# Biases and the edge-sum term of a graph network's dense products moved into TensorE's accumulation

## The chip, the cores and the metric

The kernel runs on one core of a Trainium2 chip. The metric is the device time of one execution in microseconds, from the first to the last instruction of the program with the little around it. In the texts PE is TensorE (PEld its weight loads), DVE is VectorE, ACT ScalarE, POOL GpSimd, and SP the engine that issues most transfers.

## The reference

Four graph layers over 3125 nodes of 64 features and 100,000 edges, each on a normalised input and added to x:

```python
h = jnp.maximum(_layernorm(x, axis=-1), 0.0)
x = x + L0(h, ...)   # attention; then gelu(concat(out, h) @ W1.T + b1) @ W2.T + b2
h = jnp.maximum(_layernorm(x, axis=-1), 0.0)
x = x + L1(h, ...)   # twice: z = concat(h, nbr_x, nbr_r); h = relu(z @ W + b)
h = jnp.maximum(_layernorm(x, axis=-1), 0.0)
x = x + L2(h, ...)   # (concat(h, mean(h[src]) - h)) @ W.T + b, where a node has an edge
h = jnp.maximum(_layernorm(x, axis=-1), 0.0)
x = x + L3(h, ...)   # attention; x1; then relu(x1 @ W1 + b1) @ W2 + b2; norms
```

`nbr_x` is the mean over a node's incoming edges of h at the source, `nbr_r` the mean of the edges' own attributes. `nbr_r` depends on neither layer's result, so the same values enter both rounds of L1, each time with the last 64 rows of that round's W.

## The kernel before, in words

Nodes lie in 25 chunks of 128, one chunk's 64 features side by side in SBUF tiles of 128 x 1600 (`X`, `Hn`, `XC`, `acc_n`). The program goes through these stages: sorting of the edges and tables (to about 1300 us), the first attention over 54 blocks of gathered rows (to about 3540), its merging, three message rounds r = 0, 1, 2 (the two of L1 and the one of L2, 3675 to 4325), the last attention (to about 5700) and its tail.

Every engine has its own instruction list written out by hand, with semaphores between them; order within an engine is the order of the code. What matters here are the dense steps, all made of three helpers on PE:

- `transposes(src, K)`, L1852: seven groups of up to four chunks are transposed into PSUM (`pt`, or `pw` for one call); ACT copies each group out (`transposed`, L836) before the group after next may start.
- `product(parts, width)`, L1863: for each of 25 chunks one matmul (128 columns of weights, which are the transposed nodes, and 64 moving columns, the layer's matrix) into `acc`. With more than one part the matmuls of a chunk accumulate. It raises `lin` once, at the end.
- `hidden`, L1872: the wide layer of the two feed-forward steps.

`product` is called for two early products of `nbr_r` (parts W1b[0] and W1b[1], 64 rows), once at the end of L0 (64 rows), once in each message round (128 rows: CAT holds h and the neighbours' mean), for the last attention's scores (`Asd`), and at the very end (`F2`, 128 rows).

The two early products stand on PE ahead of the merging of the first attention's results (`L2019` to `L2023`). DVE takes each out of PSUM and adds a bias (L1611 and L1615, into the tiles `NBW`); between them it adds L0's output bias to X (L1613). In the same stretch POOL issues 50 indirect gathers (L810) of the merged rows `E0`, and DVE waits for all of them (`aeg`).

In a message round DVE first copies Hn into the left half of CAT (L1648), then collects sums out of PSUM (L1654, L1667), reduces them (L1670), scales (L1671) and, for r = 2, subtracts Hn. PE transposes CAT and multiplies. DVE adds `NBW[r]` or the bias (L1676), takes the maximum with 0 (L1678, L1682) or multiplies by `hasin` (L1684), and goes on to the norm (L984 to L995) and the split into three bf16 parts (L1639 to L1642) for which PE's next round waits (`tsrc`). In the tail, DVE adds the bias of the last product to Hn beside PE (L1834) and then the product (L1836).

`bias` is a tile of 128 partitions x 5 x 64, filled by five DMAs that repeat one row on all partitions. `ones` is 128 x 128 ones.

Of the kernel before, what the change touches and what calls it, by code (L numbers as in the profile page):

```python
# [22 lines left out]
P = 128  # L23
# [65 lines left out]
def build(nc, t, out):  # L89
# [3 lines left out]
    with ctx:  # L93
# [163 lines left out]
        NBW = [OHXf[:, k * NC * D:(k + 1) * NC * D].rearrange("p (c d) -> p c d", d=D) for k in (2, 3)]  # L257
# [51 lines left out]
        bias = sb("bias", [P, 5, D])  # L309
# [199 lines left out]
        def _(sp):  # L509
# [21 lines left out]
            for k, name in enumerate(("L0_gnn_b2", "L1_gnn_b1", "L1_gnn_b2", "L2_gnn_b", "L3_gnn_b2")):  # L531
                sp.dma_start(bias[:, k, :], t[name].unsqueeze(0).to_broadcast([P, D])).then_inc(S["wts"], 16)
# [299 lines left out]
        def _(act):  # L832
# [3 lines left out]
            def transposed(K, dst=None, frm=pt):  # L836
                for b in range(-(-NC // 4)):
# [3 lines left out]
                    A.copy((T if dst is None else dst)[0:K, b * 512:b * 512 + m], frm[0:K, bank:bank + m]).then_inc(S["tc"], 1)  # L841
# [44 lines left out]
            def exponentials(x, bufs, done=0):  # L886

                for k, buf in enumerate(bufs):
                    act.wait_ge(S[x + "cx"], done + k + 1)
# [33 lines left out]
            exponentials("a", [CX0[1], CX0[2], FC0])  # L923
            transposed(D, NRT, pw)
            exponentials("a", [FX0], 3)
# [3 lines left out]
            transposed(2 * D)  # L929
            transposed(2 * D)  # L930
# [33 lines left out]
        def _(v):  # L964
# [641 lines left out]

            def bias_of(k):

                return bias[:, k, :].unsqueeze(1).to_broadcast([P, NC, D])
# [25 lines left out]
            v.wait_ge(S["lin"], 5)  # L1635
# [11 lines left out]
            for r in range(3):  # L1647
                link(V.tensor_copy(CAT[:, :, 0:D], Hn[:]))  # L1648

# [19 lines left out]
                v.wait_ge(S["cadd"], (r + 1) * ADDS)  # L1669
                link(V.tensor_reduce(XC, SUM3.rearrange("p (c k d) -> p c d k", k=3, d=D), AX, ALU.add))  # L1670
# [4 lines left out]
                v.wait_ge(S["lin"], 6 + r)  # L1675
# [165 lines left out]
        def _(pe):  # L1841
# [178 lines left out]
            for k in range(2):  # L2020
                if k:
                    pe.wait_ge(S["act"], 3)
# [112 lines left out]
```

## Time and profile before

| what | value |
|---|---|
| median of 3 runs | 5780.24 us (5774.08, 5782.4, 5780.24) |
| the profiled execution's own time | 5774.08 us |
| its span | 5772.3 us |
| busy: PE, PEld | 2521.4 us (44%), 1701.5 us (29%) |
| busy: DVE, ACT, POOL | 4013.4 (70%), 1264.9 (22%), 3584.2 us (62%) |
| mean granted TensorE clock | 0.615 |

Busy shares are averages over stages with different limits. In the page's row of slices POOL is at 7 tenths in slices 2 to 24 and about so again from slice 31, and at 0 in slices 26 to 30, the message rounds; there PE and DVE take turns. The clock is a share of 2.4 GHz, 0.50 being 1.2 GHz. An f32 matmul leaves two records on PE and two on PEld (25 matmuls are x50); an f32 transpose leaves one.

### The profile page before, as it was taken

What the parts mean: (1) busy time and instruction counts of PE and PEld (TensorE: products, weight loads), DVE (VectorE), ACT (ScalarE), POOL (GpSimd) and SP (SyncE); (2) the same over time, 40 slices, a digit from 0 to 9 for tenths busy, and PEclk for the clock granted to TensorE, in tenths of its full rate; (3) what the DMA queues carried; (4) which work ended last, traced back from release to release, by engine and by line L of the source; (5) the groups of instructions that cost most, each with busy time, mean ns of one, the idle gap of its engine ahead of it and who ended that gap; (6) DMA issues with size and microseconds to landing.
All of it is one profiled execution on the core that took longest, in us unless ns stands there. A gap on an engine that the chain in (4) does not pass through costs nothing.

```text
span 5772.3 us, 53048 instructions
## 1 busy us (share of the span) xinstructions
PE 2521.4 (44%) x13082; PEld 1701.5 (29%) x13083; DVE 4013.4 (70%) x6988; ACT 1264.9 (22%) x4424; POOL 3584.2 (62%) x3760
## 2 busy tenths in 40 slices
PE   1795101102221233333333344567662677777745
PEld 0570100001221233232332344445541232332314
DVE  9778888887874778787777785242332676767656
ACT  0000000000000111111111111000002777777741
POOL 2777777777777777777777774000006777777730
PEclk6555555555555555555555555768776888888876
DMA  6212111212222233333333331436531232232220
GB/s 241 57 54 57 50 54 49 75 36 54 56 60 67 64 86 78 80 78 80 86 77 80 78 96 42 159 108 214 161 115 26 74 91 76 83 84 83 83 88 24
DMA packets 392338, 476.76 MB, mean 83 GB/s; under 512 B 216403, under 2 KB 252309, under 8 KB 384966
## 3 DMA queue, kind: packets, MB, share of 16 engines
q1 hardware_dynamic: 136550, 279.94, 14.8%
q0 software_dynamic: 114832, 133.36, 11.3%
q10 hardware_dynamic: 140752, 61.28, 3.8%
q8 instruction: 63, 1.03, 0.1%
q14 instruction: 141, 1.16, 0.1%
HBM read 295.04 MB, written 179.24 MB: 82 GB/s over the span
## 4 chain that ended last, share of the span: by engine, by line
POOL 53%; issue 21%; DVE 11%; PE 8%; DMA 6%; ACT 0%; POOLq 0%; DVEq 0%; ACTq 0%; SPq 0%
POOL arena L780 38%; POOL rec_dram L737 11%; PE acc L2057 4%; DMA oh<-mt_dram 2%; DVE OHX L1475 2%; PE acc L2041 1%; DMA V<-in_edge_attr_dram 1%; DMA rec_dram<-V,rowst 1%; POOL own_dram L757 1%; POOL arena L810 1%; DVE arena L1667 1%; POOL pdum L730 1%; PE acc L1869 1%; DVE oh L1485 1%; DVE arena L1497 1%
## 5 line engine op out<-in xcount | busy, mean ns | idle before, releaser
L780 POOL DMA_INDIRECT arena<-tab_dram,jst x2592 | 2519.7, 972 | 778.0 <-issue 776.2
L737 POOL DMA_INDIRECT rec_dram<-V,rowst x784 | 836.2, 1067 | 231.9 <-issue 223.7
L730 POOL TENSOR_TENSOR pdum<-pdum 128x1 f32<-128x1 f32 x197 | 53.3, 270 | 990.0 <-DVE arena L1695 737.8
L1995 PE MATMUL pw<-OHX 128*128 128x128 bf16 x1632 | 208.5, 308 | 801.1 <-DVE OHX L1475 799.8
L2003 PE MATMUL acc<-arena,oh 128*128 128x64 f32 x1952 | 415.3, 411 | 252.9 <-DVE oh L1485 252.9
L2003 PEld LDWEIGHTS acc<-arena,oh 128*128 128x128 f32 x1952 | 405.5, 321 | 267.0 <-issue 267.0
L948 ACT ACTIVATE arena<-arena,ew 128x64 f32<-128x64 f32 x1728 | 417.8, 333 | 32.2 <-PE acc L2076 32.2
L948 ACT ACTIVATE OHX<-arena,ew 128x64 f32<-128x64 f32 x1728 | 417.7, 333 | 2.5
L2076 PE MATMUL acc<-OHX,ident 128*128 128x512 f32 x432 | 252.5, 750 | 371.9 <-ACT OHX L948 371.9
L1995 PEld LDWEIGHTS pw<-OHX 128*128 128x128 bf16 x1632 | 155.2, 139 | 852.1 <-DVE OHX L1475 852.1
L1497 DVE TENSOR_TENSOR arena<-arena,pt 128x1024 f32<-128x1024 f32 x108 | 131.8, 1221 | 385.8 <-DMA arena<-tab_dram,jst 383.7
L2057 PE MATMUL acc<-V,oh 128*128 x1440 | 233.9, 321 | 106.8 <-DVE arena L1667 91.1
L1667 DVE TENSOR_TENSOR arena<-arena,acc 128x192 f32 x360 | 127.6, 354 | 214.0 <-PE acc L2057 207.8
L900 ACT ACTIVATE arena<-dc 128x476 f32<-128x476 f32 x54 | 57.2, 1060 | 962.5 <-DVE dc L1466 962.5
L1942 PE MATMUL acc<-ident,oh 128*128 128x128 f32 x224 | 55.1, 427 | 487.7 <-DVE vdum L1275 487.7
L870 ACT COPY V<-arena 128x8 f32 (+1 forms) x98 | 20.1, 205 | 1122.8 <-DMA rec_dram<-V,rowst 1050.6
L2076 PEld LDWEIGHTS acc<-OHX,ident 128*128 128x128 f32 x432 | 103.2, 247 | 520.5 <-issue 520.5
L1475 DVE TENSOR_TENSOR OHX<-pt,OHX 128x2048 bf16<-128x2048 bf16 x204 | 249.5, 1223 | 5.9
L1263 DVE TENSOR_TENSOR oh<-oh 128x256 f32<-128x256 f32 x528 | 227.8, 431 | 24.6
L1098 DVE TENSOR_TENSOR OHX<-pt,arena 128x364 bf16<-128x364 bf16 x336 | 178.8, 532 | 64.2 <-PE pt L1918 18.5
L1525 DVE TENSOR_REDUCE pt<-V 128x272 f32<-128x1088 f32 x108 | 220.2, 2039 | 3.7
L2041 PE MATMUL acc<-V,oh 128*128 128x192 bf16 x1875 | 174.7, 251 | 92.4 <-DMA oh<-mt_dram 52.3
(539 smaller groups left out, 6045.2 us busy)
## 6 DMA issues: line engine op xcount, KB each, us to landing
oh<-mt_dram SPq DMA_DIRECT2D x90, 512.0 KB, 3.7
arena<-tab_dram,jst POOLq DMA_INDIRECT x2592, 2.5
arena<-rec_dram SPq DMA_DIRECT2D x122, 288.0 KB, 3.6
mt_dram<-oh ACTq DMA_DIRECT2D x272, 128.0 KB, 1.8
oh<-mt_dram SPq DMA_DIRECT2D x75, 416.0 KB, 3.9
oh<-mt_dram SPq DMA_DIRECT2D x75, 384.0 KB, 3.9
rows_dram<-V SPq DMA_DIRECT2D x27, 1056.0 KB, 4.0
rows_dram<-arena SPq DMA_DIRECT2D x27, 1056.0 KB, 4.3
```

The lines of the kernel that those rows point to most:

```text
L737: gp.indirect_dma_start(rec[:, :], bass.IndirectOffsetOnAxis(ap=rowst[:, q, k:k + 1], axis=0), recst[:, q, k, :], None).then_inc(S[f"scat{ ...
L780: gp.indirect_dma_start(hd.G[:, a.r, j, :], None, table[:, :], row_of(jst[:, a.r, j:j + 1])).then_inc(S[f"{x}g{a.r}"], 16)
L948: last = A.activation(V3r[vslot[f]][:, (k * H3 + h) * D:(k * H3 + h + 1) * D], G3[:, a.r, t, 0:D], ACT.Copy, scale=ew[:, a.q, t * H3 + h:t ...
L1263: V.tensor_tensor(o[r], a[r], b[r], op).then_inc(S["v"], 1)
L1475: V.tensor_tensor(paired(mones[c.slot].rearrange("p o t n -> p (o t) n")), iota_pairs(2 * GT, P), SD[:, bass.ds(c.u * (4 * GT), 4 * GT)].r ...
L1497: st(V.tensor_tensor(wv.rearrange("p (f k d) -> p f k d", k=RK, d=D), Ga[:, hf * 16:hf * 16 + 16, 0:D].rearrange("p (f k) d -> p f k d", k ...
L1525: ins = V.tensor_reduce(part.rearrange("p (x f) -> p f x", f=RB), V0[:, :, 2 * k:2 * k + 2].rearrange("p (f k) h e -> p f (h e) k", k=RK), ...
L1995: last = nc.tensor.matmul(unit_bank(c.slot)[:, k // 2 * P:(k // 2 + 1) * P], mones[c.slot][:, 0, k, :], mones[c.slot][:, 1, k, :], start=k ...
L2003: last = nc.tensor.matmul(o, roh[:, c.q, k, :], RG[:, c.r, k, 0:D], start=False, stop=True, skip_group_check=True)
L2041: last = nc.tensor.matmul(group_sum(a.t // 2), mring[:, a.t % 4, k, :], hsp[:, j * (3 * D):(j + 1) * (3 * D)], start=j == 0, stop=j == NC ...
L2057: last = nc.tensor.matmul(group_sum(g), mring[:, slot, g * 4 + k, :], hsp[:, bass.ds(rows[g * 4 + k] * (3 * D), 3 * D)], start=k == 0, sto ...
L2076: last = nc.tensor.matmul(row_bank(2 * f + k // RK), ident[:], V3r[vslot[f]][:, k * 512:(k + 1) * 512], start=k % RK == 0, stop=k % RK == ...
```

## The change

Three things move:

1. The early transposes and products of `nbr_r` and DVE's two adds behind them are gone. The transposes stand in round 0 behind those of CAT, into `pt`, and ACT's copies with them. In rounds 0 and 1 each chunk gets a second matmul, 64 rows of `nbr_r` with W1b[r], accumulated onto the first.
2. Five biases are no longer added by DVE. Each chunk of five products gets one more matmul of one row: `ones[0:1, :]` as weights, `bias[:, k, :]` moving. `bias` has one partition.
3. DVE's copy of Hn into CAT stands behind the collected sums instead of ahead of them.

```diff
-        bias = sb("bias", [P, 5, D])
+        bias = sb("bias", [1, 5, D])
...
-                sp.dma_start(bias[:, k, :], t[name].unsqueeze(0).to_broadcast([P, D])).then_inc(S["wts"], 16)
+                sp.dma_start(bias[:, k, :], t[name].unsqueeze(0)).then_inc(S["wts"], 16)
...
-            exponentials("a", [CX0[1], CX0[2], FC0])
-            transposed(D, NRT, pw)
-            exponentials("a", [FX0], 3)
+            exponentials("a", [CX0[1], CX0[2], FC0, FX0])
             transposed(2 * D)
             ff_up(0, ACT.Gelu, D, b1c0)
             sqrt_()
             transposed(2 * D)
+            transposed(D, NRT)
...
-            v.wait_ge(S["lin"], 3)
-            V.tensor_tensor(NBW[0], acc_n, bias_of(1), ALU.add).then_inc(S["act"], 1)
-            v.wait_ge(S["act"], 3)
-            link(V.tensor_tensor(X[:], X[:], bias_of(0), ALU.add))
-            v.wait_ge(S["lin"], 4)
-            link(V.tensor_tensor(NBW[1], acc_n, bias_of(2), ALU.add))
...
-                link(V.tensor_copy(CAT[:, :, 0:D], Hn[:]))
...
                 v.wait_ge(S["cadd"], (r + 1) * ADDS)
+                link(V.tensor_copy(CAT[:, :, 0:D], Hn[:]))
...
-                link(V.tensor_tensor(XC, acc_n, NBW[r] if r < 2 else bias_of(3), ALU.add))
                 if r == 0:
-                    link(V.tensor_scalar(Hn[:], XC, 0.0, None, ALU.max))
+                    link(V.tensor_scalar(Hn[:], acc_n, 0.0, None, ALU.max))
...
-            link(V.tensor_tensor(XC, Hn[:], bias_of(4), ALU.add))
...
-            def product(parts, width):
+            def product(parts, width, bk=None):
...
-                        last = nc.tensor.matmul(o, TL[0:K, c * P:(c + 1) * P], R, start=n == 0, stop=n == len(parts) - 1)
+                        last = nc.tensor.matmul(o, TL[0:K, c * P:(c + 1) * P], R, start=n == 0, stop=n == len(parts) - 1 and bk is None)
+                    if bk is not None:
+                        last = nc.tensor.matmul(o, ones[0:1, :], bias[:, bk, :], start=False, stop=True)
...
-            transposes(nbr_r[:], D, pw)
-            for k in range(2):
-                if k:
-                    pe.wait_ge(S["act"], 3)
-                product([(NRT, D, W1b[:, k, :])], D)
...
-            product([(T2, D, WT[0:D, 3, :])], D)
+            product([(T2, D, WT[0:D, 3, :])], D, 0)
...
-                product([(T, 2 * D, W1a[:, r, :] if r < 2 else WT[:, 4, :])], D)
+                if r == 0:
+                    transposes(nbr_r[:], D)
+                if r < 2:
+                    product([(T, 2 * D, W1a[:, r, :]), (NRT, D, W1b[:, r, :])], D, 1 + r)
+                else:
+                    product([(T, 2 * D, WT[:, 4, :])], D, 3)
...
-            product([(T2, 2 * D, F2[:])], D)
+            product([(T2, 2 * D, F2[:])], D, 4)
```

PE between the first attention and the merging, before (`pw` and `pt` are PSUM, `OHX` holds the transposed `nbr_r`, `arena` holds CAT):

```order
L2017 MATMUL pt<-ident,V 128x68
L1859 MATMUL pw<-ident,nbr_r 64x128 [waits s_tc]
L1859 MATMUL pw<-ident,nbr_r 64x128 x3
...
L1869 MATMUL acc<-W1b,OHX 128x64 [waits s_tc]
L1869 MATMUL acc<-W1b,OHX 128x64 x24
L1869 MATMUL acc<-W1b,OHX 128x64 [waits s_tc,s_act]
L1869 MATMUL acc<-W1b,OHX 128x64 x24
L1859 MATMUL pt<-ident,arena 128x128 [waits s_tc,s_ev]
```

The same place in the changed kernel, and the first dense product behind it:

```order
L2004 MATMUL pt<-ident,V 128x68
L1844 MATMUL pt<-ident,arena 128x128 [waits s_tc,s_ev]
...
L1865 MATMUL pw<-arena,WT 64x400 [waits s_upc] x6
L1854 MATMUL acc<-WT,arena 128x64 [waits s_tc,s_upc]
L1856 MATMUL acc<-bias,ones 128x64
L1854 MATMUL acc<-WT,arena 128x64
L1856 MATMUL acc<-bias,ones 128x64
```

The early block is gone, and each of the product's 25 matmuls is followed by one of the bias. PE at the end of round 0, before:

```order
L1859 MATMUL pt<-ident,arena 128x128 x3
L1859 MATMUL pt<-ident,arena 128x128 [waits s_tc]
L1869 MATMUL acc<-W1a,arena 128x64 [waits s_tc]
L1869 MATMUL acc<-W1a,arena 128x64 x24
L2041 MATMUL acc<-V,oh 128x192 [waits s_cadd,s_ml0,s_tsrc]
```

And now:

```order
L1844 MATMUL pt<-ident,nbr_r 64x128 x3
L1844 MATMUL pt<-ident,nbr_r 64x128 [waits s_tc]
L1854 MATMUL acc<-W1a,arena 128x64 [waits s_tc]
L1854 MATMUL acc<-W1b,OHX 128x64
L1856 MATMUL acc<-bias,ones 128x64
L1854 MATMUL acc<-W1a,arena 128x64
```

The transposes of `nbr_r` moved here, and three kinds of matmul alternate, of 128, 64 and 1 rows. DVE at the end of round 0, before:

```order
L1670 TENSOR_REDUCE arena<-arena 128x1600 [waits s_cadd]
L1671 TENSOR_TENSOR arena<-arena,invdeg 128x25x64 [waits s_v]
L1674 MEMSET vdum 1x1 [waits s_v]
L1676 TENSOR_TENSOR arena<-acc,OHX 128x1600 [waits s_lin]
L1678 TENSOR_SCALAR Hn<-arena 128x1600 [waits s_v]
```

And now:

```order
L1656 COPY arena<-Hn 128x25x64 [waits s_cadd]
L1657 TENSOR_REDUCE arena<-arena 128x1600 [waits s_v]
L1658 TENSOR_TENSOR arena<-arena,invdeg 128x25x64 [waits s_v]
L1661 MEMSET vdum 1x1 [waits s_v]
L1664 TENSOR_SCALAR Hn<-acc 128x1600 [waits s_lin]
```

The copy came from the start of the round to its end, and two instructions behind the product became one.

## Rows read from the trace of the kernel before

**Rows 1.** The page, the chain that ended last: shares of the span by engine
```profile
POOL 53%; issue 21%; DVE 11%; PE 8%; DMA 6%; ACT 0%; POOLq 0%; DVEq 0%; ACTq 0%; SPq 0%
```

**Rows 2.** Chain of waits in order: start us, us, what; ends of three layers
```profile
3618.26 2.94 DMA arena<-rows_dram,rend_u
...
3634.09 3.76 PE pt L1859 x16
...
3647.28 7.27 PE acc L1869 x50
...
4090.13 5.81 PE acc L1869 x50
...
4095.96 1.84 DVE arena L1676
...
4097.82 1.00 DVE arena L1682
...
5737.33 10.94 PE acc L1869 x50
```

**Rows 3.** Timeline: start us, us, engine line op out<-in xcount [idle before]; early block
```profile
3547.31 5.49 PE L1859 MATMUL pw<-ident,nbr_r 128*64 128x128 f32 x25
...
3564.14 10.92 PE L1869 MATMUL acc<-W1b,OHX 64*128 64x64 f32 x50 [1.92 <-DVE OHX L1611]
...
3563.01 0.94 POOL L810 DMA_INDIRECT arena<-rows_dram,rend_u  x1 [0.30 <-issue]
3564.12 1.83 DVE L1613 TENSOR_TENSOR X<-X,bias 128x1600 f32<-128x1600 f32 x1
...
3564.25 2.51 POOL L810 DMA_INDIRECT arena<-rows_dram,rend_u  x1 [0.30 <-issue]
```

**Rows 4.** Timeline, start of the first message layer
```profile
3675.08 1.81 DVE L1648 COPY arena<-Hn 128x1600 f32<-128x1600 f32 x1
...
3678.79 1.44 PE L2041 MATMUL acc<-V,oh 128*128 128x192 bf16 x8 [24.26 <-DMA oh<-mt_dram]
```

**Rows 5.** Groups by shape on DVE: busy us, mean ns | idle before
```profile
L1548 DVE COPY nbr_r<-acc 128x1600 f32<-128x1600 f32 x1 | 1.8, 1824 | 0.0
```

**Rows 6.** Timeline, ahead of the last product
```profile
5721.19 1.82 DVE L1834 TENSOR_TENSOR arena<-Hn,bias 128x1600 f32<-128x1600 f32 x1
```

**Rows 7.** Stretches: us, PE busy (x records), PEclk, DMA share, GB/s
```profile
3647.28:3654.50 7.22, 7.22 (x50) 0.78 0.00 0
3651.00:3652.00 1.00, 1.00 (x9) 0.67 0.00 0
3875.60:3881.50 5.90, 5.79 (x50) 1.00 0.01 3
5737.30:5748.30 11.00, 10.93 (x50) 0.50 0.01 1
```

**Rows 8.** Timeline of PE's weight loads where the stationary tile changes
```profile
53.15 0.50 PEld L1902 LDWEIGHTS pw<-cnt,tri 128*128 128x128 f32 x2
53.70 0.50 PEld L1903 LDWEIGHTS pw<-tri,OHX 25*128 25x128 f32 x2
...
1318.48 0.50 PEld L1971 LDWEIGHTS acc<-zrow 1*128 1x128 f32 x2 [0.33 <-issue]
...
5583.43 0.23 PEld L2084 LDWEIGHTS acc<-ident,OHX 128*128 128x128 f32 x1
5583.64 0.13 PEld L2085 LDWEIGHTS acc<-ident,OHX 128*8 128x8 f32 x1
...
5598.25 0.18 PEld L2090 LDWEIGHTS pt<-ident,OHX 8*128 8x128 f32 x1 [0.33 <-issue]
```

**Rows 9.** One line's PE records: min/median/max ns, first and last start
```profile
L1902 PE MATMUL pw<-cnt,tri x2: 388/398/408, 53.1 to 53.4; 128*128 128x25 f32 x2
...
L1869 PE MATMUL acc<-W1a,arena x50: 275/275/323, 3875.6 to 3881.1; 128*128 128x64 f32 x50
...
L1869 PE MATMUL acc<-F,arena x50: 421/421/472, 5737.3 to 5747.8; 128*128 128x64 f32 x50
```

More of the change, by code:

```diff
@@ L256, in build @@
         NRT = OHXf[0:D, 0:2 * NC * D]
-        NBW = [OHXf[:, k * NC * D:(k + 1) * NC * D].rearrange("p (c d) -> p c d", d=D) for k in (2, 3)]
         SUM3 = area(0, 3)
@@ L834, in _, with transposed @@
             ntc, nln = [0], [0]
-            def transposed(K, dst=None, frm=pt):
+            def transposed(K, dst=None):
                 for b in range(-(-NC // 4)):
@@ L840, in transposed @@
                     bank = (ntc[0] % 2) * 512
-                    A.copy((T if dst is None else dst)[0:K, b * 512:b * 512 + m], frm[0:K, bank:bank + m]).then_inc(S["tc"], 1)
+                    A.copy((T if dst is None else dst)[0:K, b * 512:b * 512 + m], pt[0:K, bank:bank + m]).then_inc(S["tc"], 1)
                     ntc[0] += 1
@@ L884, in _, with exponentials @@
                 act.wait_ge(S[f"scat{q}"], SG * 16 * GT)
-            def exponentials(x, bufs, done=0):
+            def exponentials(x, bufs):
                 for k, buf in enumerate(bufs):
-                    act.wait_ge(S[x + "cx"], done + k + 1)
+                    act.wait_ge(S[x + "cx"], k + 1)
                     A.activation(buf, buf, ACT.Exp).then_inc(S[x + "cb"], 1)
@@ L1681, in _ @@
                 if r == 1:
-                    link(V.tensor_scalar(XC, XC, 0.0, None, ALU.max))
+                    link(V.tensor_scalar(XC, acc_n, 0.0, None, ALU.max))
                 else:
-                    link(V.tensor_tensor(XC, XC, hasin[:].unsqueeze(2).to_broadcast([P, NC, D]), ALU.mult))
+                    link(V.tensor_tensor(XC, acc_n, hasin[:].unsqueeze(2).to_broadcast([P, NC, D]), ALU.mult))
                 link(V.tensor_tensor(X[:], X[:], XC, ALU.add))
@@ L1833, in _ @@
             V.memset(vdum[:, 0:1], 0.0).then_inc(S["ev"], 1)
-            link(V.tensor_tensor(XC, Hn[:], bias_of(4), ALU.add))
-            v.wait_ge(S["lin"], 10)
-            link(V.tensor_tensor(Hn[:], XC, acc_n, ALU.add))
+            v.wait_ge(S["lin"], 8)
+            link(V.tensor_tensor(Hn[:], Hn[:], acc_n, ALU.add))
             norm(Hn[:], Hn[:], 3, 4)
@@ L1850, in _, with transposes @@
             ntp, nln, nup = [0], [0], [0]
-            def transposes(src, K, into=pt):
+            def transposes(src, K):
                 for b in range(-(-NC // 4)):
@@ L1858, in transposes @@
                     for j in range(min(4, NC - 4 * b)):
-                        last = nc.tensor.transpose(into[0:K, bank + j * P:bank + (j + 1) * P], src[:, 4 * b + j, :], ident[:])
+                        last = nc.tensor.transpose(pt[0:K, bank + j * P:bank + (j + 1) * P], src[:, 4 * b + j, :], ident[:])
                     last.then_inc(S["tp"], 1)
                     ntp[0] += 1
-            def product(parts, width):
+            def product(parts, width, bk=None):
                 pe.wait_ge(S["tc"], ntp[0])
```

8 lines of the change are left out of this document (3 added, 5 removed).

## The prediction

> **What bounds the kernel now.** I read the page's chain of waits first. POOL carries 53% of it, and the rest passes from engine to engine [rows 1]. So an instruction matters only where its engine is the one waited for, and the next view is the chain in order of time, around the lines that the diff touches. From 3618 to 4354 us POOL has nothing to do and the chain runs in single file: last gather landed, transposes on PE (3634.09), product (3647.28), DVE's add; at the end of every layer again a product (4090.13), then DVE (4095.96, 4097.82); and at the very end the last product (5737.33) [rows 2]. Nothing lies beside a product there. Whatever is added to one reaches the end of the program in full.
>
> The early block that the change removes is the opposite case. Seven groups of transposes and two products run on PE from 3547.31 to 3575 [rows 3], while the chain goes through POOL's 50 gathers, whose last lands at 3621 [rows 2]. PE then sits idle until 3634. Removing that block gives nothing on PE, ACT, or for DVE's two sums out of PSUM.
>
> **One thing in the block is on the path.** The gathers take 0.94 us each, but the one issued at 3564.25 took 2.51, and beside it DVE ran L1613, an add with both inputs in SBUF (3564.12). The gather at 3563.01, beside L1611, whose one input is PSUM, took 0.94 [rows 3]. L1613 goes, so I take 2.51 - 0.94 = 1.6 us off. Bounds: 0 and 1.6.
>
> **What a bias matmul costs.** 125 are added: 25 in each of five products. An f32 matmul here is two passes. A warm product of 25 takes 5.79 us at clock 1.00, a cold one 10.93 at 0.50 [rows 7]: 0.231 and 0.437 us each, or 0.116 and 0.219 a pass. A bias row has as many weight columns (128) and moving columns (64) as its neighbour, so without anything else it costs the same 0.231 to 0.437. The new thing is alternation: full-height (128 rows) or 64-row matmuls stand next to one-row ones. Where the tile's height changes in the trace, the next weight load starts late. PEld waits 0.33 us with nothing to wait for at 1318.48 (128 rows to 1) and at 5598.25 (128 to 8), and no such gap stands between 5583.43 and 5583.64, where the height stays and only the columns change [rows 8]. The clean price is the matmul that has such a change on each side, L1902: from its load at 53.15 to the next matmul's at 53.70 are 0.55 us, cold, for 25 columns [rows 8], where two passes without a change need 0.437. With 64 columns a pass lasts 417 to 421 ns instead of 398 [rows 9], so I take 0.57 for every matmul in an alternating product, the old ones included. Warm, a pass is modelled at 275 ns rather than 417, and the second starts 0.10 sooner: 0.57 - 0.14 - 0.10 = 0.33. Bounds for one matmul: 0.231 (warm, no drain) and 0.60.
>
> The Trainium skill, TensorEngine Tiling (Array Packing), Key Properties, says that changing the tiling mode, not just the tile, drains TensorE; the rows agree, with 0.33 us. The same section says that different tiles load and multiply in parallel, by which a one-row matmul would hide behind its neighbour; that is the last rival.
>
> **The clock.** Products of 128 rows start and end at 1.00. The 64-row product at 3647.28 starts at 1.00 too, but the clock falls in the slice from 3651, four microseconds in; 4.0 us at 1.00 and 3.2 at 0.50 give its mean of 0.78 [rows 7]. Of the new streams a half or a third of the matmuls carry one row, with waits between, so the 64-row product is the row they are nearest to. I let each of the four products that now start at 1.00 run 4.0 us warm and the rest at 0.50. The last starts at 0.50 and stays there.
>
> **The sum,** on the profiled execution (5774.08 us, span 5772.3). A chunk of two matmuls costs 1.14 cold and 0.66 warm, a chunk of three 1.71 and 0.99.
> - First layer (64 rows + bias): 4.0/0.66 = 6.1 chunks warm, 18.9 x 1.14 = 21.5; 25.5 against 7.2 before: +18.3.
> - Message layers 1 and 2 (128 + 64 rows + bias): 4.0/0.99 = 4.0 warm, 21 x 1.71 = 35.9; 39.9 against 5.8: +34.1 each, +68.2.
> - Message layer 3 (128 + bias): 25.5 against 5.8: +19.7.
> - Last product: 25 x 1.14 = 28.5 against 10.9: +17.6.
> - The seven groups of nbr_r transposes now stand behind those of CAT, with PE, ACT and DVE in line: 5.49 us at the old place [rows 3], 0 hidden: +5.5.
> - DVE: the copy of Hn into CAT ran beside PE's wait for data (3675.08, PE starts at 3678.79 [rows 4]); now it stands behind the last added group and ahead of the reduce: 3 x 1.85 = +5.6. In return, in layers 1 and 2 the add (1.84 in the chain) and the max (1.00) [rows 2] become one max that reads PSUM. PSUM reads of that size take 1.82 [rows 5], not 0.99: 2.84 - 1.82 = 1.0 saved twice. Layer 3 loses the add: 1.9. Together +1.7. L1834 at the end ran beside the transposes [rows 6]: nothing saved.
> - L1613: -1.6.
>
> 18.3 + 68.2 + 19.7 + 17.6 = 123.8, and 5.5 + 1.7 - 1.6 = 5.6: +129.4, which is 5903.5 us. The profiled execution is the fastest of the three shown, 6.2 below their median, and from the median it would be 5909.6. I forecast 5907. Its own range is 5890 to 5928. The lower end has no drain between 128 and 64 rows (0.437 instead of 0.57 for one matmul in three, 3.3 us in each middle product) and two more microseconds warm in each of four products, at 0.7 saved per microsecond. The upper end has all matmuls at 0.60, cold: 30.0 - 7.2 and 30.0 - 5.8 and 30.0 - 10.9 for the products of two, 45.0 - 5.8 twice for those of three, together 144.5, and 5.6.
>
> The smaller DMAs of the biases (one row instead of 128) are behind nothing that waits: PE's first matmul waits for all weights, but POOL's scatter, which the chain follows, waits for DVE. I take 0. The change adds no wait for another engine; it takes one away (PE's second early product waited for L1611), and nothing new is queued behind a waiting instruction.
>
> **Rivals.**
> - *No drain in these streams.* The gap at 5598 could belong to transposes or to the tile's neighbours. Then a matmul is 0.231 or 0.437, a chunk of two 0.462 or 0.874, one of three 0.693 or 1.311. With 4.0 us warm: 18.3 - 7.2, 29.2 - 5.8 twice, 18.3 - 5.8, 21.9 - 10.9 = 81.4, and 5.6: 5861 to 5867. For: each row with the gap is a single change, never a stream. Against: there are three of them, all 0.33.
> - *The drain, but the clock stays up,* because PE never pauses: 16.5 - 7.2, 24.8 - 5.8 twice, 16.5 - 5.8, 28.5 - 10.9 = 75.6, and 5.6: 5855 to 5861. For: three products keep 1.00 today. Against: the 64-row one doesn't.
> - *Neither:* 11.6 - 7.2, 17.3 - 5.8 twice, 11.6 - 5.8, 21.9 - 10.9 = 44.2, and 5.6: 5824 to 5830.
> - *Not slower:* the one-row passes run in another part of the array beside their neighbours, for nothing, and the fuller stream brings the last product up to 1.00. Then only the 64-row halves of layers 1 and 2 (5.8 each), transposes and DVE remain: -1.4 + 11.6 - 5.1 + 5.6 = +10.7, just inside what counts as no change. It decides only if a bias matmul costs under 0.01 us. Against: matmuls here follow each other at their load's pace whatever they carry. For: no row shows a one-row matmul between others.
>
> **How the numbers follow.** Forecast 0.73; no drain 0.12; warm 0.07; neither 0.03; not slower 0.02; 0.03 for anything else. From what the runs show, 0.2% (11.6 us) is the least that can be told from no change. Everything but the last rival is slower by more: the transposes and 64-row matmuls alone are 17 us. Range 5855 to 5930, which holds the first three cases.
>
> **What would show it.** Right: PE spends 25 to 29 us in the first, fourth and last of the five products, 38 to 43 in the two middle ones; loads idle by "issue" inside the products; a clock of 0.50 in their second halves; span elsewhere unchanged; no gather over 1 us beside DVE. Wrong at the drain: 18 us for a product of two with no idle loads. Wrong at the clock: 1.00 throughout. Wrong altogether: products of 6 us.

## The result, and the profile after

The change makes the kernel slower: 5926.8 us (5918.0 to 5931.2, four runs) against 5778.8 us, a ratio of 1.0254 with a 95% interval of 1.0238 to 1.0272. 5907 was forecast, in a range of 5855 to 5930, with 5890 to 5928 for the mechanism held likeliest; the direction and the place were right, and the loss is about a sixth larger than forecast.

The page of the changed kernel, first busy time by engine, then the chain's shares, to be read against [rows 1]:

```profile
PE 2662.1 (45%) x13332; PEld 1808.8 (31%) x13333; DVE 4000.1 (68%) x6981; ACT 1264.8 (21%) x4424; POOL 3582.9 (60%) x3760
...
POOL 50%; issue 20%; DVE 13%; PE 11%; DMA 5%; ACT 0%; POOLq 0%; DVEq 0%; SPq 0%; ACTq 0%
```

PE's share of the chain rose from 8% to 11%. The five products as stretches (us, PE busy and records, PEclk, DMA share, GB/s), to be held against [rows 7]:

```profile
3647.26:3676.58 29.32, 29.32 (x100) 0.53 0.00 0
3903.10:3947.81 44.71, 44.71 (x150) 0.52 0.00 0
4156.54:4201.85 45.31, 45.31 (x150) 0.51 0.00 1
4425.54:4455.07 29.53, 29.53 (x100) 0.53 0.00 1
5868.80:5899.70 30.90, 30.90 (x100) 0.50 0.00 0
```

PE is busy in all of each stretch, and the clock's mean is close to 0.50. Up to VectorE's next instruction the products take 29.4, 44.8, 45.4, 29.6 and 30.9 us, against 7.3, 5.8, 5.8, 5.8 and 11.0: 144.1 of the 151.4 us by which the span grew.

The timeline of the first product shows the price of one matmul. PE's rows alone, start us, us, at the full clock and a little later at half of it:

```profile
3647.62 0.43 PE L1856 MATMUL acc<-bias,ones 1*128 1x64 f32 x2
...
3647.98 0.43 PE L1854 MATMUL acc<-WT,arena 64*128 64x64 f32 x2
...
3651.37 0.68 PE L1856 MATMUL acc<-bias,ones 1*128 1x64 f32 x2
...
3651.98 0.69 PE L1854 MATMUL acc<-WT,arena 64*128 64x64 f32 x2
```

One row is one matmul of two passes. From start to start they are 0.36 us apart warm and 0.61 cold, whichever of the two comes first; in a product of 128-row matmuls of the kernel before, from start to start, 0.22 and 0.43 (the prediction's 0.231 and 0.437 are whole stretches divided by 25). Two stretches say when the clock fell:

```profile
3647.25:3649.25 2.00, 2.00 (x12) 1.00 0.00 0
3649.25:3649.75 0.50, 0.50 (x3) 0.50 0.00 0
```

Two microseconds after the start it is down, not four.

The chain of waits at the end of the first message layer (start us, us, what):

```profile
3882.41 0.37 DVE arena L1653
...
3882.80 1.83 DVE arena L1656
...
3884.65 5.67 DVE arena L1657
...
3892.34 5.57 PE pt L1844 x24
```

The copy of Hn (L1656) now stands in the chain, between the last added group and the reduce. The transposes, with those of nbr_r behind CAT's, run from 3892.34 to the product at 3903.10: 10.8 us, 4.9 more than before.

### The profile page after: what moved, and what is told of

It reads as the page before. It is cut to its first block, busy times and chain, and to the rows that moved or that the text cites. A ratio compares the mean times of both kernels' runs of the same rounds, so it can differ in the third digit from the quotient of the medians.

```text
span 5923.7 us, 53534 instructions
## 1 busy us (share of the span) xinstructions
PE 2662.1 (45%) x13332; PEld 1808.8 (31%) x13333; DVE 4000.1 (68%) x6981; ACT 1264.8 (21%) x4424; POOL 3582.9 (60%) x3760
## 4 chain that ended last, share of the span: by engine, by line
POOL 50%; issue 20%; DVE 13%; PE 11%; DMA 5%; ACT 0%; POOLq 0%; DVEq 0%; SPq 0%; ACTq 0%
POOL arena L779 35%; POOL rec_dram L736 11%; PE acc L2039 4%; DMA oh<-mt_dram 2%; DVE OHX L1473 2%; PE acc L1854 2%; PE acc L1856 1%; PE acc L2023 1%; POOL own_dram L756 1%; DMA V<-in_edge_attr_dram 1%; DMA rec_dram<-V,rowst 1%; PE acc L1990 1%; DVE oh L1483 1%; DVE arena L1495 1%; DVE V L1515 1%
```

## Is it the change of height, or the added matmul?

Three runs split the new products. All price statements below are from start to start of neighbouring matmuls in the timeline.

**No bias matmuls; VectorE adds the biases.**

```diff
-product([(T, 2 * D, W1a[:, r, :]), (NRT, D, W1b[:, r, :])], D, 1 + r)
+product([(T, 2 * D, W1a[:, r, :]), (NRT, D, W1b[:, r, :])], D)
```

> The changed kernel without its 125 bias matmuls: VectorE adds all five biases again, one more addition of 1.8 us in each layer. The sum of nbr_r's part stays in the products of message layers 1 and 2, so these two still change between a tile of 128 rows and one of 64 in every chunk, and no product has a tile of one row. Theory 1 (every change of the tile's height drains TensorE, 128 to 64 as well): 25 x 2 x 0.616 = 30.8 us for each of these two products, less some 1 to 2 us for the microseconds at the full clock: 29 to 30. The first product is back at 7.3 us, that of layer 3 at 5.8, the last at 11.0. Time: the five products fall by 22.1 + 23.7 + 19.9 + 2 x 10 = 85 us, VectorE's additions give some 7 back: 5926 - 78 = 5848 us. Rival (only a tile of one row drains; between 128 and 64 rows a matmul costs what it does in a stream of one height): the two products are 25 x 2 x 0.231 = 11.6 us at the full clock to 25 x 2 x 0.437 = 21.9 us at half of it, and the time is 5813 to 5833 us.

Measured: 5837.1 us, ratio to the kernel before 1.0095 (1.0078 to 1.0112). 5848 was expected, and the miss is one of adding up: the sum took 10 us for each middle product, and its own 45 less 29.5 gives 15.5; with that the terms say 5836. One term was off as well, the first product took 9.2 us instead of 7.3 (below). The products of the first two message layers, and layer 3's:

```profile
3885.11:3913.15 28.04, 28.04 (x100) 0.57 0.00 0
4123.38:4153.50 30.12, 29.94 (x100) 0.52 0.00 0
4379.67:4385.48 5.81, 5.79 (x50) 1.00 0.00 0
```

Tiles of 128 and 64 rows alternate, none of one row, and each matmul costs 0.62 us cold. So 64 rows behind 128 pay the same as one row behind 128. The rival, 11.6 to 21.9 us, falls.

**As many matmuls, each bias one as high as its neighbour.**

```diff
-last = nc.tensor.matmul(o, ones[0:1, :], bias[:, bk, :], start=False, stop=True)
+last = nc.tensor.matmul(o, sel[0:parts[-1][1], :], bias[0:parts[-1][1], bk, :], start=False, stop=True)
```

> The changed kernel with as many matmuls, but each bias matmul has as many rows as the matmul it stands behind: 64 in the first product and in message layers 1 and 2, 128 in layer 3 and in the last product. Its left operand is a tile with ones in row 0 and zeros below, its right operand holds the bias in every row, so the sum is the same. The height then never changes in the first product, in layer 3's and in the last, and changes twice in each chunk of layers 1 and 2 (128, 64, 64). Theory 1 (it is the change of height that costs, not the added matmul): the first product 25 x 2 x 0.231 = 11.6 us at the full clock to 18 with 4 us of it, layer 3 11.6 us (its stream is all 128 rows, where the clock has stayed up) and at most 18, the last 21.9 us; layers 1 and 2 25 x (2 x 0.616 + 0.437) = 41.7 us, less 1 to 2. Time: 5926 - (29.4 - 15) - (29.6 - 11.6) - (30.9 - 21.9) - 2 x 4 = 5877 us. Rival (what costs is a small matmul more, or the accumulation into the same columns of PSUM, whatever the height): all five products as now, 29 to 31 us and 45 us, and 5926 us.

Measured: 5880.9 us, 1.0175 (1.0158 to 1.0192), where 5877 was expected. The products of the first layer, of the first message layer, of layer 3 and of the last layer:

```profile
3645.79:3663.90 18.11, 18.11 (x100) 0.60 0.00 0
3892.14:3931.30 39.16, 39.16 (x150) 0.54 0.00 0
4406.71:4418.12 11.41, 11.38 (x100) 1.00 0.01 1
5825.73:5845.90 20.17, 20.17 (x100) 0.54 0.00 1
```

Layer 3 fell from 29.5 to 11.4 us with exactly as many matmuls accumulated into the same columns. Two things are in these 18 us, the change of height and the clock, which now stayed at 1.00. The last product, at half the clock for nearly all of its length in both kernels, fell from 30.9 to 20.2 us; that is close to what the height alone does. In the message layer two of three matmuls still change height, which PE's timeline shows within one chunk (128, 64 and 64 rows):

```profile
3901.38 0.69 PE L1857 MATMUL acc<-W1a,arena 128*128 128x64 f32 x2
3902.00 0.69 PE L1857 MATMUL acc<-W1b,OHX 64*128 64x64 f32 x2
3902.48 0.63 PE L1859 MATMUL acc<-bias,sel 64*128 64x64 f32 x2
```

The chunk takes 1.66 us: two prices of 0.62 and one of 0.43.

**The same 125 one-row matmuls, eight in a row.**

```diff
-                for c in range(NC):
...
+                for q in range(0, NC, 8):
+                    cs = range(q, min(q + 8, NC))
+                    for n, (TL, K, R) in enumerate(parts):
+                        for c in cs:
...
+                    for c in cs if bk is not None else ():
+                        last = nc.tensor.matmul(acc[:, c * width:(c + 1) * width], ones[0:1, :], bias[:, bk, :], start=False, stop=True,
+                                                skip_group_check=True)
```

> The changed kernel with exactly its 125 one-row bias matmuls of 64 columns, in another order: in each bank of PSUM first the eight matmuls of the first part, then the eight of the second, then the eight bias matmuls. The height of the tile changes 7 times in a product of two parts and 11 in one of three, not 49 and 74 times. Theory (a switch of height costs 0.18 us at half the clock and 0.13 at the full one, a one-row matmul itself costs what its neighbour does): 50 matmuls x 0.437 + 7 x 0.18 = 23.1 us cold for a product of two parts, 75 x 0.437 + 11 x 0.18 = 34.8 for one of three; with about 2 us at the full clock in the first four: 21 and 32.7 instead of 29.5 and 45. Time 5926 - 8.3 - 12.3 - 12.5 - 8.4 - 7.6 = 5877 us. Rival (the price belongs to each one-row matmul, 0.36 us of it in the changed kernel, whatever its neighbours): in the products of two parts nothing is gained, and in those of three only the 0.18 of the 64-row ones, 4.5 us each: 5917 us.

Measured: 5874.4 us, 1.0157 (1.0142 to 1.0173), where 5877 was expected and 5917 by the rival. Runs of 8 matmuls (16 passes) in layer 3's product, PE alone:

```profile
4399.90 3.67 PE L1858 MATMUL acc<-bias,ones 1*128 1x64 f32 x16
4403.50 3.67 PE L1855 MATMUL acc<-WT,arena 128*128 128x64 f32 x16
4407.10 3.67 PE L1858 MATMUL acc<-bias,ones 1*128 1x64 f32 x16
```

Eight one-row matmuls take 3.60 us, and so do eight of 128 rows: seven at 0.43 and one at 0.61. A one-row matmul costs what one of 128 rows does. What costs is each change of height: 0.18 to 0.19 us at half the clock (0.61 to 0.62 less 0.43) and 0.14 at the full one (0.36 less 0.22).

## What the clock adds

**Bias first, four one-row matmuls for each product; then the parts, 25 in a row.**

```diff
+                    for q in range(4):
+                        m = min(8, NC - 8 * q)
+                        nc.tensor.matmul(acc[:, q * 512:q * 512 + m * D], ones[0:1, :], bias[:, bk, :].unsqueeze(1).to_broadcast([1, m, D]),
+                                         start=True, stop=True, skip_group_check=True)
```

> The changed kernel with the same sums in another order. Each product first writes the bias into all of its PSUM with four one-row matmuls (one for each bank, up to 512 columns), then runs the 25 matmuls of the first part in a row, then in layers 1 and 2 the 25 of the second part in a row. The height of the tile changes once or twice in a product instead of 50 to 75 times. Theory 1 (the price is paid for each change): four one-row matmuls of 512 columns are eight passes, 1.7 us at the full clock if a column takes as long as in the rows of before, up to 3.5 at half of it; the first product 7.3 + 1.7 to 3.5, layer 3 5.8 + 1.7 to 3.5, the last 10.9 + 3.5, layers 1 and 2 5.8 + 5.8 to 10.9 + 1.7 to 3.5 (13 to 20 us). The gain on the changed kernel is 18 to 20, 20 to 22, 16.5 and 2 x (25 to 31): about 110 us, and 5811 to 5822 us. Rival 1 (the price belongs to one-row matmuls themselves, some 0.3 us for each pass whatever stands beside it): the same four matmuls cost the same here, so it can't be told from theory 1 by the bias alone, but then the 64-row matmuls of layers 1 and 2 cost nothing extra in the run where VectorE adds the biases. Rival 2 (the accumulation itself costs, since each chunk writes its PSUM columns two or three times): layers 1 and 2 stay over 30 us.

Measured: 5846.2 us, 1.0114 (1.0097 to 1.0131). The gain is 80 us instead of the 110 expected, and this miss taught most. Almost no change of height is left, and the matmuls run at their old spacing, but at half the clock. Layer 3's product, its first microsecond, the next, and its 25 matmuls of 128 rows:

```profile
4372.24:4373.24 1.00, 1.00 (x3) 1.00 0.00 0
4373.24:4374.24 1.00, 1.00 (x3) 0.54 0.00 0
4376.95:4387.87 10.92, 10.92 (x51) 0.50 0.00 0
```

The same 25 matmuls take 5.79 us before, at 1.00. (The seeding, as the four bias matmuls are called from here on, was also misjudged, at 1.7 to 3.5 us; it takes 3.9 to 5.8.)

**The same, with seeds of 128 rows.**

```diff
-                        nc.tensor.matmul(acc[:, q * 512:q * 512 + m * D], ones[0:1, :], bias[:, bk, :].unsqueeze(1).to_broadcast([1, m, D]),
+                        nc.tensor.matmul(acc[:, q * 512:q * 512 + m * D], sel[:], bias[:, bk, :].unsqueeze(1).to_broadcast([P, m, D]),
```

> The grouped kernel once more, but the four matmuls that write the bias into PSUM have 128 rows instead of one (a left operand with ones in row 0 and zeros below, the bias in every row of the right one). Same count, same columns, same order; the only other change is that the first product's and layers 1 and 2's 64-row matmuls still follow another height once. In the grouped run the clock fell 1.5 to 2.6 us after the start of each seeding, and every one of the 128-row matmuls behind it ran at 0.50 (10.87 us instead of 5.8). Theory (it is the one-row matmuls, whose passes leave TensorE nearly empty, that bring the clock down): here layer 3 keeps 1.00 to its end, 3.4 + 5.8 = 9.2 us instead of 15.7; in layers 1 and 2 the first 25 matmuls take 5.8 us and the 64-row ones 6 to 11: 15 to 20 us instead of 26; first product 11 to 14 instead of 15; the last starts cold as before: 17. Time 5846 - 6.5 - 2 x 8.5 - 2 = 5820 us (5814 to 5826). Rival (the clock falls because the products of the changed kernel start later or take longer, whatever their rows): no gain, 5846 us.

Measured: 5807.9 us, 1.0043 (1.0027 to 1.0058), 12 us faster than expected. Layer 3's product and the last one:

```profile
4353.40:4361.99 8.59, 8.59 (x58) 1.00 0.00 0
...
5777.45:5787.76 10.31, 10.30 (x58) 0.83 0.01 2
```

Only the number of rows of four matmuls for each product differs between the two runs, and layer 3's product is 8.6 us instead of 15.6; the first three products are shorter too, 9.8 instead of 15.0, 17.3 instead of 26.4 and 16.2 instead of 25.7 us. The last product starts at 0.50, as before the change, but the clock comes up during the seeding: with four more matmuls it is 0.7 us shorter than the kernel's before. The Trainium skill, TensorE: Matmul & The Clock Gate, What's actually happening, puts the clock down to how busy PE has been. Here the traces do not agree, if busy means that matmuls follow each other without a pause: PE stands busy for the 45 us of the changed kernel's third product, at 0.51, and these two runs, both busy throughout each product, differ in the rows of its four seeds alone.

**All 325 matmuls with 128 rows.** The changed kernel in its own order, with the selector of the run above (`sel`, ones in row 0 and zeros below) for the bias and 64 rows of zeros below the weights of the first product and of nbr_r's part.

```diff
-last = nc.tensor.matmul(o, ones[0:1, :], bias[:, bk, :], start=False, stop=True)
+last = nc.tensor.matmul(o, sel[:], bias[:, bk, :], start=False, stop=True)
...
-product([(T2, D, WT[0:D, 3, :])], D, 0)
+product([(T2, P, WT[:, 3, :])], D, 0)
...
-product([(T, 2 * D, W1a[:, r, :]), (NRT, D, W1b[:, r, :])], D, 1 + r)
+product([(T, 2 * D, W1a[:, r, :]), (NRT, P, W1b[:, r, :])], D, 1 + r)
```

> The changed kernel with all its 325 matmuls in the five products, in their order, every one of 128 rows: the bias matmuls by a left operand with ones in row 0 and zeros below, nbr_r's part and the first product by weights with 64 rows of zeros added. No tile height changes inside a product. Theory: a matmul costs 0.223 us at the full clock, where all-128-row streams have stayed: 11.2 us for the products of two, 16.8 for those of three; against 29.4, 44.8, 45.4, 29.6 and 30.9 us now that is 18.2 + 28.0 + 28.6 + 18.4 + 9 to 19.7 (the last starts cold) = 102 to 113 us less: 5813 to 5825 us. Rival (the clock falls in these longer products too, some 4 us in): 17.6 and 28.9 us, 5926 - 12 - 16 - 16 - 12 - 9 = 5861 us.

Measured: 5835.1 us, 1.0088 (1.0072 to 1.0103), 10 us over the expected span. Second, third and last product:

```profile
3890.37:3907.34 16.97, 16.96 (x150) 1.00 0.00 1
4116.66:4133.62 16.96, 16.96 (x150) 1.00 0.01 2
...
5782.24:5803.83 21.59, 21.59 (x100) 0.50 0.00 1
```

The products sum to 78.5 us, as the terms with a cold last one say (78), so the 10 us do not lie in them; parts of the program that the edits don't touch differ by some microseconds from run to run (below). 45 us became 17 with nothing taken out. The last product shows the limit: its stream of 128 rows and 64 columns began at 0.50 and stayed there for 21.6 us, as it did before the change [rows 7]. So the padded streams kept a full clock where they began with it, in four products of this run, and this one did not gain it.

**The kernel before, its 64-row products padded.** Nothing of the change is in this run.

```diff
-product([(T2, D, WT[0:D, 3, :])], D)
+product([(T2, P, WT[:, 3, :])], D)
...
-product([(T, D, Asd[:].rearrange("p s h -> p (s h)"))], 2 * H3)
+product([(T, P, Asd[:].rearrange("p s h -> p (s h)"))], 2 * H3)
...
-hidden(F1[:], D, 8)
+hidden(F1[:], P, 8)
```

> The kernel before with one thing changed: three weight tiles of 64 rows (those of the first layer's product, of the product with Asd, and F1 of the last layer's hidden stage) get 64 rows of zeros below, and their matmuls run over all 128 rows, whose lower half of data is whatever finite values lie there. Same count, same columns, same sums, no change of order; only the number of rows that TensorE works on differs. Theory (streams of 128 rows keep the clock at 1.00 or bring it up, streams of 64 or of one row let it fall): first product 5.8 us instead of 7.3, the product with Asd 5.8 instead of 7.1, the hidden stage of the last layer some 7 us instead of 9.8 (with 128 rows the first layer's takes 6.6), and the last product 5.8 instead of 11.0 at a clock of 1.00. Together 11 us less: ratio 0.9981. Rival 1 (the clock goes by how busy TensorE is, whatever rows it uses): nothing changes, ratio 1.000, the last product 11.0 us at 0.50. Rival 2 (only the stages without pauses gain, and the hidden stage, which waits for ScalarE, still lets the clock fall): 1.5 + 1.3 = 2.8 us, ratio 0.9995.

Measured: 5778.2 us against 5785.6 for the kernel before, 0.9988 (0.9979 to 0.9997): faster, by about two thirds of the expected 11 us. First product, product with Asd, last hidden stage, last product:

```profile
3649.99:3655.78 5.79, 5.79 (x50) 1.00 0.00 0
4349.24:4356.25 7.01, 7.01 (x50) 0.80 0.00 0
5729.75:5736.90 7.15, 6.45 (x16) 1.00 0.00 0
5736.92:5742.72 5.80, 5.79 (x50) 1.00 0.01 3
```

And in the kernel before, the product with Asd and the last hidden stage:

```profile
4346.95:4354.07 7.12, 7.12 (x50) 0.79 0.00 0
5727.52:5737.30 9.78, 9.11 (x16) 0.63 0.00 0
```

From profile to profile the first product is 1.5 us shorter, the hidden stage 2.6 and the last product 5.1 [rows 7], 9.2 together. The product with Asd (16 moving columns) is not: 7.0 us, and the clock still fell in it.

How much of this is the padding's? The run with more additions, described below, has the code of the kernel before in all these stages, unpadded, in its one profile. First product, layer 3's product, last hidden stage and last product:

```profile
3646.99:3653.59 6.60, 6.59 (x50) 0.86 0.00 0
4321.62:4330.21 8.59, 8.59 (x50) 0.65 0.00 0
5739.90:5746.37 6.47, 6.43 (x16) 1.00 0.00 0
5747.05:5757.54 10.49, 10.49 (x50) 0.52 0.01 2
```

The same code took 7.2, 5.8, 9.1 and 10.9 us in the kernel before. (The values in X differ from there on. They do not in the run without bias matmuls, where the first product took 9.2.) So a stage with the same code can run at another clock the next time, and 2.6 us in one stage of one profile prove nothing. The hidden stage without padding kept 1.00 in two of eleven profiles, with it in both; the first product without padding or bias took 6.6, 6.7, 7.2 and 9.2 us in four. What remains is the count: over all thirteen profiles of this document, from the first layer's product on, 26 of the 30 products of 128 rows and 64 columns that began at 1.00 kept it to their end, and none of the 30 that had matmuls of fewer rows in them did. The timed gain, some 7 us with an interval from 2 to 12, agrees with that. The four exceptions (two here, and one each in the runs with equal heights and with 128 rows ahead) say that padding is no guarantee.

## The small terms

**More additions beside the gathers** (the kernel before; X comes out wrong, since L0's bias goes into it three times):

```diff
-            link(V.tensor_tensor(X[:], X[:], bias_of(0), ALU.add))
             v.wait_ge(S["lin"], 4)
-            link(V.tensor_tensor(NBW[1], acc_n, bias_of(2), ALU.add))
+            for _ in range(3):
+                link(V.tensor_tensor(NBW[1], acc_n, bias_of(2), ALU.add))
+            for _ in range(3):
+                link(V.tensor_tensor(X[:], X[:], bias_of(0), ALU.add))
```

> The kernel before, with more additions on VectorE beside POOL's gathers: the addition with one input in PSUM is made three times in a row, and after it X = X + bias, whose inputs both lie in SBUF, three times in a row (L0's bias is so added three times to X, which changes the output). Theory (an addition with both inputs in SBUF holds up one gather of POOL, one with an input in PSUM none): three gathers of 2.5 us instead of 0.94, each beside one of the three additions in SBUF, none beside the three that read PSUM, and the first layer's product starts 3 us later than before. Rival A (the slow gather has a fixed place among the gathers, whatever VectorE does): one slow gather, at the same number in the row as before. Rival B (any VectorE operation of that length can do it): slow gathers beside the PSUM additions too.

Measured: one execution, 5783.4 us. The timeline at the start of the SBUF additions:

```profile
3579.07 0.94 POOL L810 DMA_INDIRECT arena<-rows_dram,rend_u  x1 [0.30 <-issue]
3580.08 5.54 DVE L1617 TENSOR_TENSOR X<-X,bias 128x1600 f32<-128x1600 f32 x3
3580.32 2.41 POOL L810 DMA_INDIRECT arena<-rows_dram,rend_u  x1 [0.30 <-issue]
3583.03 1.55 POOL L810 DMA_INDIRECT arena<-rows_dram,rend_u  x1 [0.30 <-issue]
3584.89 1.55 POOL L810 DMA_INDIRECT arena<-rows_dram,rend_u  x1 [0.30 <-issue]
3586.75 0.94 POOL L810 DMA_INDIRECT arena<-rows_dram,rend_u  x1 [0.30 <-issue]
```

All gathers beside the three PSUM additions before it took 0.94 or 0.95 us. Three are slow, all beside the SBUF additions, with 2.7 us lost, not 4.7: only the first loses 1.5, the next two 0.6 each. Which additions do it was right, their price in a row was not. The rows say why: each slow gather ended 0.8 us after the end of the addition it had met (with a third of the 5.54 us for one addition, 3582.73 against 3581.93, and so on; in [rows 3] 3566.76 against 3565.95), so it lost what was left of that addition, and the second and third gathers met theirs late. The Trainium skill, SBUF — State Buffer, Who interferes with whom, says that a DVE instruction with two SBUF inputs contends with a GpSimd instruction that reads SBUF; the gather of [rows 3] and these three agree with it.

**The copy of Hn moved back** to the start of each message layer, the rest as in the changed kernel:

```diff
             for r in range(3):
+                link(V.tensor_copy(CAT[:, :, 0:D], Hn[:]))
...
                 v.wait_ge(S["cadd"], (r + 1) * ADDS)
-                link(V.tensor_copy(CAT[:, :, 0:D], Hn[:]))
```

> The changed kernel with one line moved back: VectorE copies Hn into CAT at the start of each message layer, beside TensorE's wait for data, and not behind the last added group. Theory: 1.83 us less between the last group and the transposes in each of the three layers, 5.5 us in all, and nothing lost at the start of a layer; 5921 us. Rival: at the start of a layer the copy now holds up VectorE's first group and gives the time back: 5926 us.

Measured: one execution, 5927.8 us, where 5921 was expected. Four executions of the changed kernel lie between 5918 and 5931, so this one shows neither a gain nor its absence. The copy did leave the chain between the last group and the reduce in all three layers. But the stretch from the split of Hn to the last added group was long in this run: 188.5, 186.8 and 185.8 us, sum 561.0, against 553.2 in the changed kernel. Is that the price of the early copy? Six profiles with the copy early (before, this one, the padded, the PSUM and SBUF additions, and the two with biases ahead) have sums of 554.4 to 561.0, mean 556.8; seven with it late 553.2 to 558.9, mean 556.2. The two extremes happen to be the two kernels compared. The scatter, some 2 us either way, is of the size of the term. That the copy is worth its 5.5 us rests on the chain and on these means; no timed comparison shows it.

## A version that beats both

**Biases on TensorE, but ahead of the waits** (the kernel before, the early block reduced to the transposes). `bias_ahead` is the seeding with four one-row matmuls, `edges_ahead` nbr_r's part, whose operands have a 65th row for the bias:

```diff
+            bias_ahead(0)
+            pe.wait_ge(S["act"], 3)
             pe.wait_ge(S["ev"], 3)
...
+                pe.wait_ge(S["cadd"], (r + 1) * ADDS)
+                if r < 2:
+                    edges_ahead(r)
+                else:
+                    bias_ahead(3)
                 pe.wait_ge(S["ev"], 4 + r)
```

> The kernel before, with the biases on TensorE at places where it is idle. The transposes of nbr_r stay early. Their result gets a 65th row of ones and the weights W1b a 65th row that holds the bias, so that nbr_r's part and the bias of message layers 1 and 2 are one run of 25 matmuls of 65 rows, issued while VectorE reduces SUM3 (PE waits 8.4 us there in the kernel before). The biases of the first layer and of layer 3 are written into PSUM by four one-row matmuls of 512 columns, also ahead of the wait for VectorE. The last bias stays with VectorE. No product changes the tile's height from one matmul to the next. Theory: the early products, L1611, L1613 and L1615 go, one slow gather with them (-1.6 us); in layers 1 and 2 the sum and the maximum become one maximum out of PSUM (-1.0 each), layer 3 loses its sum (-1.9): 5.5 us off the kernel before if the clock of the transposes and products stays as it is there: a ratio of 0.999. Rival: PE's new work ahead of the transposes changes when the clock rises and falls, as the one-row matmuls did in the run that groups them; then each product of layers 1 to 3 that runs at half the clock costs 5.1 us more, up to 15 us together, and the time is 5782 to 5792 us.

Measured: 5776.6 us (eleven executions) against 5782.2, 0.9994 (0.9985 to 1.0003): it can be told neither from no difference nor from the 0.999 expected. One loss of its own the profile shows: the 65-row matmuls of the first round ran at 0.60 and ended at 3872.30, when VectorE had been done since 3870.6. The product with Asd took 9.65 us instead of 7.12. This the edit need not have done, since that product took 9.18 us in the run with more additions, whose code is there the kernel before's.

```profile
3863.01:3872.30 9.29, 9.29 (x51) 0.60 0.16 45
4344.79:4354.44 9.65, 9.65 (x50) 0.57 0.01 2
```

**The same with 128 rows everywhere, and the padding of above.**

```diff
-        NRT = OHXf[0:D + 1, 0:2 * NC * D]
+        NRT = OHXf[:, 0:2 * NC * D]
...
-        W1a = sb("W1a", [P, 2, D]); W1b = sb("W1b", [D + 1, 2, D])
+        W1a = sb("W1a", [P, 2, D]); W1b = sb("W1b", [P, 2, D])
...
-                    nc.tensor.matmul(acc[:, q * 512:q * 512 + m * D], ones[0:1, :], bias[:, bk, :].unsqueeze(1).to_broadcast([1, m, D]),
+                    nc.tensor.matmul(acc[:, q * 512:q * 512 + m * D], sel[:], bias[:, bk, :].unsqueeze(1).to_broadcast([P, m, D]),
```

> The run that puts the biases ahead of the waits, and the padding of the run beside it, together: the bias seeds of the first layer and of layer 3 have 128 rows, nbr_r's operand is filled up to 128 rows (row 64 ones, 63 of zeros) with weights of 128 rows that hold the bias in row 64, and the three padded products. No stream of that kernel after the attention of the first layer has fewer than 128 rows. In the first such run the 65-row matmuls took 9.3 us at half the clock in the first round and ended after VectorE had, so that the first message layer's product started 2 us late, and the product with Asd took 9.7 instead of 7.1. Theory: those two losses go, the gain of VectorE's removed operations stays (5.5 us), the padding adds its own (up to 11): 5782 - 14 = 5768 us, ratio 0.9975 (0.9965 to 0.9985). Rival (the matmuls ahead take the clock's good time, and the transposes behind them run cold): 5776 us, ratio 0.999, as in the first run of that kind.

Measured: 5770.6 us (seven executions) against 5785.6, 0.9973 (0.9961 to 0.9984). It is faster than the kernel before by some 15 us, as expected, and than the changed one by some 155. nbr_r's part and layer 3's product:

```profile
3868.41:3874.20 5.79, 5.79 (x50) 1.00 0.25 72
...
4320.64:4329.24 8.60, 8.60 (x50) 0.65 0.00 0
```

The first now ends beside VectorE's work. The second is a loss of 2.8 us that nothing predicted: a 128-row product whose clock fell to 0.50 after 2.6 us. The same product fell after the same 2.6 us in the run with more additions (8.59 us at 0.65, above), which has no seeding ahead, so the seeding is not needed for it. Why the clock holds in one such product and not in another is open.

## Why the prediction was right, and where it was off

- *What bounds the kernel, and that nothing hides the added matmuls.* Right: 144.1 of the 151.4 us lie in the five products, all of it in the chain.
- *A change of height drains, between 128 and 64 rows as well.* Right, and now shown by three runs that vary height, count and order. The size was short: 0.57 cold and 0.33 warm were taken from one change of another shape [rows 8] and scaled, 0.61 to 0.62 and 0.36 were measured, the cold one above the prediction's upper bound of 0.60. In the first product, at 4 us warm, that alone is some 2.4 of the 3.8 us missed. Of the three gaps of 0.33 us that the prediction counts, [rows 8] has two; at 53.70 no gap is marked, and the 0.55 us are the way from load to load.
- *The clock stays up for 4.0 us.* This is the step that missed. It was taken from one execution of the 64-row product of [rows 7]; the clock of the new products fell 2.0, 2.2, 1.3 and 2.0 us after their starts, which at 0.7 us for each microsecond is 1.4 us more in the first product. Nor is 4.0 us a property of the 64-row product: in the run without bias matmuls, where it is as before, the clock fell 2.0 us in. "Products of 128 rows start and end at 1.00" goes too far: the last one of [rows 7] begins and ends at 0.50. The reading behind it, that streams with fewer rows lose the clock and 128-row ones keep it, was right as a direction: one-row seeds brought it down and 128-row seeds did not. It did not hold everywhere: not in the product with Asd, where the clock fell in all thirteen profiles, padded or not, nor in the four 128-row products named above.
- *The sum of the products.* 123.8 forecast; +22.1, +38.9, +39.5, +23.7 and +19.9 measured. Price and clock together are these 20 us. The prediction's own sign of being right, 25 to 29 us for the products of two parts and 38 to 43 for those of three, was missed by all five (29.4, 29.6, 30.9; 44.8, 45.4), and their sum came within a microsecond of the prediction's worst case of 144.5. That the time still lies in the range owes as much to the width of the range as to the sum.
- *The transposes of nbr_r*: +5.5 forecast, +4.9 measured.
- *VectorE*: +1.7 forecast. The stretches from one product to the next, without the transposes of nbr_r, changed by +0.5, 0.0, +1.0 and -1.2, together +0.3; the scatter of the message layers is larger than what was to be seen.
- *L1613 and its gather*: -1.6 forecast. From the first scatter to VectorE's first instruction behind the gathers 70.2 us became 68.6 (3552.22 to 3620.81 after). Right for the stretch, but the changed kernel had come to that place 1.1 us later, and its first product starts when it did before (3647.26 against 3647.28), so the total shows none of it.
- *Not in the forecast*: the product with Asd, which the change doesn't touch, went from 7.2 to 8.8 us, since the clock fell sooner in it. Over the thirteen profiles it takes 7.0 to 9.7 us, so this may be chance.
- *The rivals.* No drain (5861 to 5867) is out by the price of every matmul; a clock that stays up, by the stretches at 0.50; free one-row passes, by 0.61 us each. The last one's second half, a fuller stream that brings the last product up to 1.00, did not happen in the changed kernel, but in the run with 128-row seeds the clock came up during them.

## What to carry to other kernels

Before folding a small matmul (a bias, a rank-one term) into a stream, compare its tile height with its neighbours', not only its passes: pad the small operand to their height with zeros, or collect the small ones in a row. Look at the granted clock of the stream too, and in more than one execution, since the same product can run at another clock the next time: padding 64-row matmuls to 128 rows cost nothing here, and the kernel without the change became some 7 us faster by it. And where an engine has idle time ahead of a wait, work put there is free only if it ends before the wait does.

## What the runs showed that was not expected

- A matmul whose height differs from its neighbour's costs 0.19 us more at half the clock and 0.14 at the full one, and it makes no difference whether 1, 64 or 128 rows come first.
- Four one-row matmuls of 512 columns ahead of a product cost it 7 us: the same product with 128-row seeds took 8.6 instead of 15.6 us. Four more full-height matmuls made the last product shorter (10.3 against 11.0 us with the bias in it).
- Three SBUF additions in a row cost POOL's gathers 2.7 us, not three times what one costs, since a gather loses only what is left of the addition it meets.
- Stages with the same code ran at another clock in another execution: the last hidden stage took 6.5 or 9.1 us, layer 3's product 5.8 or 8.6.
- The message layers' length scatters by some 2 us between profiles of kernels whose code is the same there, so that edits of 5 us in 5800 can be read from a chain and not from a total.
